# Moving the first layer-1 key product and its copy ahead of the head rounds

**Trace summary.** How to read it: one execution, slowest core, us unless ns; L and a number is a source line. 1 busy time by engine, 2 the same in 40 slices (tenths; PEclk the granted TensorE clock), 3 DMA queues, 4 the chain that set the end, 5 groups by cost and what they waited for, 6 DMA issues and landing times.

```text
span 928.6 us, 16209 instructions
## 1 busy us (share of the span) xinstructions
PE 900.4 (97%) x5610; PEld 603.2 (65%) x5610; DVE 669.0 (72%) x2179; ACT 601.4 (65%) x1671; POOL 203.9 (22%) x316
## 2 busy tenths in 40 slices
PE   6899999999999999999999999999999999999998
PEld 3555575767665567577675567666757565757686
DVE  5999883763889786475598978366478988837468
ACT  3887426972789634795378943499267984369735
POOL 3211002862000000476000000077400000028500
PEclk9999999999999999999999999999999999999999
DMA  9500000000000010000000010000000000000000
GB/s 293 212 1 2 29 1 23 2 1 1 1 1 25 1 28 24 1 2 2 1 0 11 15 29 1 23 1 2 1 0 1 19 7 1 1 0 2 2 1 23
DMA packets 14560, 18.35 MB, mean 20 GB/s; under 512 B 3088, under 2 KB 11664, under 8 KB 14480
## 3 DMA queue, kind: packets, MB, share of 16 engines
q1 hardware_dynamic: 12288, 15.40, 5.0%
q10 hardware_dynamic: 2064, 1.91, 0.7%
q0 software_dynamic: 128, 0.01, 0.0%
HBM read 15.21 MB, written 2.10 MB: 19 GB/s over the span
## 4 chain that ended last, share of the span: by engine, by line
PE 71%; DVE 15%; ACT 9%; issue 3%; DMA 1%; POOL 0%; SPq 0%; DVEq 0%; ACTq 0%
PE bank L1238 27%; PE bank L1253 9%; PE bank L1512 6%; PE bank L1598 6%; PE bank L1492 5%; PE bank L1344 5%; ACT ring L668 4%; PE bank L1400 3%; DVE row_max L1045 3%; PE bank L1377 3%; ACT ring L712 2%; PE bank L1467 1%; PE bank L1478 1%; ACT ring L553 1%; PE bank L1562 1%
## 5 line engine op out<-in xcount | busy, mean ns | idle before, releaser
L460 POOL TENSOR_TENSOR rstd<-var_eps,minus_half 128x2 f32<-128x2 f32 x32 | 23.3, 734 | 535.4 <-DVE var_eps L883 535.4
L478 POOL TENSOR_TENSOR ring<-ring,row_inv 128x256 f32<-128x256 f32 x192 | 112.1, 612 | 95.4 <-DVE row_inv L1140 95.4
L553 ACT ACTIVATE ring<-bank 128x512 f32<-128x512 f32 x224 | 123.6, 612 | 14.3 <-PE bank L1253 14.1
L1253 PE MATMUL bank<-ident_s,ring 128*128 128x128 f32 x768 | 105.0, 279 | 5.1 <-DVE ring L1053 2.6
L1253 PEld LDWEIGHTS bank<-ident_s,ring 128*128 128x128 f32 x768 | 82.8, 141 | 39.2 <-issue 15.7
L712 ACT ACTIVATE ring<-ring,row_max 128x256 f32<-128x256 f32 x192 | 95.1, 497 | 17.3 <-DVE row_max L1133 17.3
L668 ACT ACTIVATE ring<-bank,row_max 128x256 f32<-128x256 f32 x192 | 88.2, 496 | 4.1 <-DVE row_max L1045 4.1
L1133 DVE CUSTOM_DVE_ANT_0 ring<-bank,maskbias 128x256 f32<-128x256 f32 x192 | 70.7, 420 | 23.4 <-issue 23.4
L1045 DVE TENSOR_REDUCE row_max<-bank 128x2 f32<-128x512 f32 x128 | 79.3, 681 | 4.2 <-PE bank L1377 3.4
L1238 PE MATMUL bank<-wgu_s,act_s 128*128 128x352 f32 x256 | 78.4, 459 | 0.0
L1238 PE MATMUL bank<-ctxT_s,wk_s 128*128 128x512 f32 x160 | 76.4, 600 | 0.0
(11 more groups left out here) (190 smaller groups left out, 1747.9 us busy)
## 6 DMA issues: line engine op xcount, KB each, us to landing
x_s<-x SPq DMA_DIRECT2D x4, 512.0 KB, 3.9
ctxT_s<-ctxT SPq DMA_DIRECT2D x4, 512.0 KB, 4.2
w_s<-w SPq DMA_DIRECT2D x2, 1024.0 KB, 16.2
out<-act_s SPq DMA_DIRECT2D x16, 128.0 KB, 1.7
wk_s<-wk SPq DMA_DIRECT2D x1, 1024.0 KB, 13.5
wv_s<-wv SPq DMA_DIRECT2D x1, 1024.0 KB, 14.9
wq_s<-wq SPq DMA_DIRECT2D x1, 1024.0 KB, 16.4
wo_s<-wo SPq DMA_DIRECT2D x1, 1024.0 KB, 17.5
```

The source lines that it names most:

```text
L478: ins = pool.tensor_tensor(probs1[i % PRING1][:, a, :], probs1[i % PRING1][:, a, :], row_inv[:, i, a:a + 1].to_broadcast([P, SEQ]), ALU.mult)
L553: act.activation(probsT[u % TRING][:, :, :].rearrange("p a q -> p (a q)"), psum(at, key)[:], ACT.Copy).then_inc(drain(at, key), 1)
L1253: ins = pe.transpose(psum(at, key)[:, c * SEQ + a * P:c * SEQ + (a + 1) * P], tile[:, a, c * P:(c + 1) * P], ident_s[:])
```

**Old kernel.**

- time, median of 3: 930.45 us (930.3 to 930.96)
- profiled execution: time / span: 930.45 us / 928.6 us
- TensorE matmul busy: 900.4 us, 97%
- VectorE, ScalarE, GpSimd busy: 669.0, 601.4, 203.9 us
- chain that ended last: PE 71%, DVE 15%, ACT 9%
- 24 to 48 us (opening): PE, DVE, ACT busy: 21.22, 22.42, 19.26 us
- 48 to 90 us (opening): PE, DVE, ACT busy: 39.06, 39.54, 37.50 us
- 256 to 282 us (first crossing): PE, DVE, ACT busy: 25.81, 22.90, 21.83 us
- 282 to 325 us: PE, DVE, ACT busy: 42.67, 36.15, 33.63 us

**Reference program.**

```python
x = x + L0_xattn(layernorm(x), ctx, ctx)          # 16 heads of 16, softmax over 256 keys, clip
x = x + L0_ffn(layernorm(x))                      # FP4 fake-quantized gate, up, down, 704 wide
x = x + L1_xattn(layernorm(x), ctx, ctx, mask)    # 16 heads of 64, masked
x = x + L1_ffn(layernorm(x))                      # piecewise-linear GELU, 1024 wide

# layer 0 attention, per head
scores = q @ k.T / 4 ; attn = softmax(scores) ; attn = clip(attn, 1e-12)
out = (attn / attn.sum()) @ v @ Wo.T + bo
# layer 1 keys: k1 = ctx @ W_K, which depends on nothing but the context
```

**Change tried.** In the crossings the first key product moves ahead of the rounds, into bank 5, and ScalarE copies it out between the exponentials of units 1 and 2 of round 0. Before, TensorE made it behind the scores of round 1 and ScalarE copied it after the first two transposes. In the opening it moves to the head of round 1, ahead of the transposes, in bank 7. There both layer-0 keys are made and copied before the input transposes are, ScalarE's pass over the first weight piece (piece_steps(0)) comes behind them, and the pass over the second (piece_steps(1)) comes ahead of the exponentials and not behind those of round 0. TensorE waits for all of the layer-0 values and queries at the head of the rounds and no longer where each is first used.

```diff
+KEYS_AHEAD = 1
 # banks
-        jobs.add(("q0", c), c if with_last_layer else 7 * c)
+        jobs.add(("q0", c), c)
     if with_last_layer:
         jobs_last_out(jobs)
+        for m in range(KEYS_AHEAD):
+            jobs.add(("k1", m), 5)
...
-        jobs.add(("k1", r - 1), 7)
+        if not with_last_layer or r > KEYS_AHEAD:
+            jobs.add(("k1", r - 1), 7)
 # ScalarE, layer0_heads
-                    if with_weights and r == 1:
-                        piece_steps(1)
                     if r >= 1:
                         first = 4 * (r - 1)
-                        key_first = r > 1
-                        if key_first:
+                        if with_weights or r > KEYS_AHEAD:
                             layer1_key(at, r - 1)
                         for i in (first, first + 1):
                             evacuate_probsT(at, 0, i)
-                        if not key_first:
-                            layer1_key(at, r - 1)
...
                         for i in round_units0(r):
+                            if r == 0 and i == 2 and not with_weights:
+                                layer1_key(at, KEYS_AHEAD - 1)
                             exponentials(i)
 # ScalarE, opening
+            layer0_keys(opening_pass)
+            layer0_inputs(opening_pass)
             piece_steps(0)
-            layer0_keys(opening_pass, [0])
-            layer0_inputs(opening_pass)
-            layer0_keys(opening_pass, [1])
             act.wait_ge(query_mask, 6)
             for c in range(KEY_CHUNKS):
                 layer0_query(opening_pass, c)
+            piece_steps(1)
 # TensorE, layer0_scores
-                if r % (ROUNDS0 // KEY_CHUNKS) == 0:
-                    pe.wait_ge(*is_drained(at, ("q0", r // (ROUNDS0 // KEY_CHUNKS))))
+                if r == 0:
+                    for c in range(KEY_CHUNKS):
+                        pe.wait_ge(*is_drained(at, ("q0", c)))
 # TensorE, layer0_heads
+                for t in range(TILES):
+                    pe.wait_ge(*is_drained(at, ("v0", t)))
                 for r in range(1, ROUNDS0 + 2):
-                    key_first = r > 1
-                    if r <= ROUNDS0 and key_first:
+                    if r <= ROUNDS0 and (with_weights or r > KEYS_AHEAD):
                         layer1_key(at, r - 1)
...
-                    if r == 2:
-                        for t in range(TILES):
-                            pe.wait_ge(*is_drained(at, ("v0", t)))
...
                             layer0_scores(at, r)
-                            if not key_first:
-                                if with_weights:
-                                    pe.wait_ge(wk1_loaded, 16)
-                                layer1_key(at, r - 1)
 # TensorE, opening
-            layer0_keys(opening_pass, [0])
+            layer0_keys(opening_pass, range(KEY_CHUNKS))
...
-            layer0_keys(opening_pass, [1])
...
+            pe.wait_ge(wk1_loaded, 16)
             layer0_heads(opening_pass, 0, True)
 # TensorE, crossings
                 last_out(crossings[g], g, range(6, FC1))
+                for m in range(KEYS_AHEAD):
+                    layer1_key(crossings[g], m)
                 layer0_heads(crossings[g], g + 1, False)
```

More of the change, by code:

```diff
@@ L647, in last_layer, with layer0_keys @@
                         layer0_query(at, m - (FC1 + AHEAD - KEY_CHUNKS))
-            def layer0_keys(at, chunks=range(KEY_CHUNKS)):
-                for c in chunks:
+            def layer0_keys(at):
+                for c in range(KEY_CHUNKS):
                     act.wait_ge(*is_filled(at, ("k0", c)))
```

**Effect.** The edit cost 0.69% of the run time.

The changed kernel takes 936.9 us (median of 4, 935.5 to 938.69) against 930.59 us: the ratio is 1.0069, with a 95% interval of 1.0056 to 1.0084. It is slower, by 6.3 us, and the forecast was 936.2 us. The profiled execution took 935.95 us, with a span of 934.1 us. Of the 33 executions of the changed kernel on record the lowest took 935.5, the median 937.16 and the highest 938.7 us. So the profiled one lies in the lower third, and its 5.5 us of added span are less than the loss of a typical execution.

A forecast was written before the change was run, and what follows sets the result against it. TensorE was taken to bound the crossings, and TensorE, VectorE and ScalarE to share the limit in the opening's VectorE and round trip. Sum: 930.45 + 4.8 (crossings) + 1.0 (opening) = 936.2 us, range 933.4 to 938.4.

The forecast's parts named there:

- TensorE is full in the crossings, so a stall is paid in full: First of the three crossings: TensorE is busy 25.81 of 26.00 us, so a stall there is paid in full.
- The copy delays the exponentials, and TensorE waits 1.6 us for the banks, 4.8 us in three crossings: Crossings: TensorE, ready at 264.3, waits until 265.9 for all four banks: 1.6 us each, 4.8 us in three.
- ScalarE must first copy the key product, in front of the exponentials of units 2 and 3: Crossings: the 0.60 us copy ends at 263.9; units 2 and 3 then need four 0.45 us pieces, to about 265.8.
- The opening costs 1.0 us because ScalarE's pass over the first weight piece comes late and holds VectorE back: Opening: the pass ends near 18.5, VectorE's rounding moves by 2.7 us, row maxima come about 1.8 us later; net 1.0 us.
- The key product fills TensorE's 1.24 us wait in the opening: Opening: the key product put ahead fills TensorE's 1.24 us wait, but then stands in front of the transposes.
- Taking the key product out from between scores and transposes: Opening: the key product no longer stands between scores and transposes, so about 0.8 us is won back by round 1.

**Why the prediction was right, and where its steps were not.**

The kernel became slower by 6.3 us (930.59 to 936.9), close to the forecast of 5.8 us (936.2). The main cause is the key copy that ScalarE has to do in front of the exponentials of units 2 and 3 in the three crossings. ScalarE reaches it 2.73 us before TensorE has finished the product, and the scores of the next round can't start until those exponentials have freed their banks. With that copy alone moved behind the exponentials of all four units, and TensorE's order left as changed, the kernel took 933.26 us in place of 936.9. With only the crossings changed the kernel took 935.0 us against 930.5, with only the opening changed 932.4: 4.5 and 1.9 us, together 6.4. The forecast had 4.8 and 1.0 us. That their sum came so near is in part luck: the crossings were priced 0.3 us too high and the opening 0.9 us too low, and the opening's price stood on a cause that the runs don't bear out.

- *TensorE is full in the crossings, so a stall is paid in full.* Right. Each crossing ends 1.49 us later in the trace, and no later round gives any of it back.
- *The copy delays the exponentials, and TensorE waits 1.6 us for the banks, 4.8 us in three crossings.* The mechanism was right and the size near: 1.49 us and 4.5 us. The forecast had it as one wait. It is two, 0.34 us ahead of a transpose that needs bank 5, held by the key product, and 1.20 us ahead of the scores. The first was overlooked, and in the trace with ScalarE's order mended it is still there, where a crossing takes 0.23 us more than before.
- *ScalarE must first copy the key product, in front of the exponentials of units 2 and 3.* Right. Those exponentials were ready: with the copy behind them they ran straight on from those of units 0 and 1. The Trainium skill, "PSUM — Partial Sum Buffer", section "Engine vs sequencer instructions", calls ScalarE's queue strictly first in, first out. The trace agrees: ScalarE idled 2.73 us in front of a copy that wasn't ready, with exponentials behind it, the first of which, queued ahead of the copy, began at 262.17 us, before the product itself (263.10 us).
- *The opening costs 1.0 us because ScalarE's pass over the first weight piece comes late and holds VectorE back.* The size fits the profiled execution (1.03 us), though not the median (1.9 us), and the reason was wrong, so the fit is luck. The row maxima did come 1.92 us later (24.48 us against 22.56, forecast 1.8), but there VectorE waited 0.50 us for the scores, not for its own work. The overlooked step is the wait of the first scores for both query chunks (by its own semaphore, and because the second chunk now lies in bank 1, which those scores need), which stops TensorE for 1.84 us, and through the value products delays the key product and all of round 1. With only the opening changed the kernel took 932.4 us on one chip. On another, where the kernel before had 930.73 us, the same with the weight piece's pass put back took 932.52 us, with the query wait and the second chunk's bank put back 931.67 us, and with all of these put back 930.47 us. In the traces, from the first key product to the layer-0 output, these give back nothing, 0.85 us and 1.37 us. VectorE's lateness is real, but it is hidden as long as the query wait is there, and the other way round a part of the query wait's gain is hidden behind VectorE.
- *The key product fills TensorE's 1.24 us wait in the opening.* Only partly, and the sum had no price for the product standing in front of the transposes: it begins with a wait of its own for the values, 0.71 us, and the transposes behind it start 3.2 us later than before (30.57 against 27.39). Taking the key product out from between scores and transposes then won back 2.2 us (31.59 to 32.62 for the next transposes), more than the 0.8 us forecast.
- *Missing in the sum: the spread.* The 33 executions of the changed kernel lie between 935.5 and 938.7 us, the four of before between 930.3 and 930.96. It comes with only the opening changed (931.13 to 934.24, ten executions) and not with only the crossings changed (934.82 to 935.14, four), and it is why the median loses 1.9 us to the opening where the trace of one execution shows 1.0. One source is shown: the moment when TensorE leaves its lower speed moves the first key product between 11.76 and 13.29 us, and in the new opening the queries follow it at a fixed distance. By estimate these 1.53 us take the lowest time of the opening alone, 931.13 us, to 932.66, which is the highest that it had at a mean granted clock of 1.000 (the 0.999 of the lowest comes from the last 2 us of its span). The rest goes with the clock. Of the 33 executions the 14 at 1.000 reach 937.18 us, the ten at 0.998 lie between 937.75 and 938.05 and the five at 0.996 between 938.62 and 938.7. One such dip is in a trace, that of the kernel with the query wait and the pass both put back (0.998): TensorE was at its lower level from about 46 to 49 us, which cost 0.43 us. No execution at 0.996 was traced. That the query wait takes part is only argued: with it put back none of ten executions was over 931.89 us and all were at 1.000, with the weight piece alone put back one had 933.89 us; but with both put back two of ten were at 0.998 again, at no more than 930.99 us. Why the changed opening dips deeper, and what each dip costs there, stays open.

**What to carry to other kernels.**

Work moved ahead on one engine needs the copy out of its bank placed anew on the other: the copy of its result belongs where the product will be ready, and not ahead of ready steps of a round trip that gives back banks. When several things in a start-up are moved at once, look for the latest of the parallel chains before pricing one of them; a delay that is real can cost nothing beside a longer one. Waiting once for everything, or giving a part that is used late a bank that is needed early, can be a cost even if it looks like tidying: here TensorE waited 1.84 us for a chunk that isn't used until round 4, and putting its wait and its bank back gave about 1 us.

**What the runs showed of the hardware.**

TensorE's ramp at the start differs between executions of nearly the same code: the weight loads of its opening products change from 0.86 us apart to 0.43 us apart between 9.51 and 10.05 us in one profile and between 12.07 and 12.86 us in another, with the same start at 6.78 us. By the ratio that is the step from the lower of its two levels (1.2 GHz) to the higher (2.4 GHz), though the granted clock in the profile's table reads 1.00 for that stretch (6 to 14 us). The Trainium skill, "TensorE: Matmul & The Clock Gate", Part 1, section "What's actually happening", says that the number of matmuls run at the low level at kernel start varies from run to run; the eight profiles here agree, with first key products between 11.76 and 13.29 us. What was not expected is that the order of the opening decides whether this reaches the end of the kernel. Later in the opening the table does show the clock: it read 0.96, 0.50 and 0.68 from 44 to 50 us in one of the eight profiles, after TensorE had been idle for 1.45 us, and 1.00 in the seven others, each of which has an idle of 1.41 to 1.45 us at the same place.
